# First query tile normed ahead of the others, first set's y stored by slot and gathered, last shared products block by block

## The diff under test

Three things. (1) The norm of the first query tile is taken by itself: its statistics, inverse root and application come before those of tiles 1 to 3, which are applied and transposed in steps 0 and 1 of the attention; the statistics of the second batch move from step 0 to step 1. (2) The first set's y is stored by slot, in three plain DMAs that ScalarE issues after tiles 3, 7 and 12, into y_slots_dram, and six indirect gathers (three query tiles, two experts each) bring it into y_in; GpSimd issues them when all three stores have landed, ahead of the scatters of the second set. The 13 scatters of the first set and its plain reload are gone. (3) The last shared down products go through the four blocks of the hidden layer one by one, each as soon as it is squared, instead of after all four.

```diff
-Y_BEFORE = 12
+Y_STORES = ((0, 4), (4, 8), (8, TILES[0]))
...
+        y_slots_dram = nc.dram_tensor("y_slots_dram", (TILES[0] * P, D), F32).ap()
...
-        X_BANK = (6, 7, 4, 5)
+        X_BANK = (6, 7, 6, 7)
...
-        def load_y(eng, b, k):
-            eng.wait_ge(y_out[b], 16 * TILES[b])
+        def load_y(eng, k):
+            eng.wait_ge(y_out, 16 * TILES[1])
             rows_k = rows_of(y_dram[k * B * S:(k + 1) * B * S, :])
-            if b == 0:
-                eng.dma_start(y_in[0][:, k, :, :], rows_k[:, 0, 0:SETS[0][1], :]).then_inc(y_in_done[0], 16)
-            else:
-                eng.dma_start(y_in[1][:, k, TB - SETS[0][1]:, :], rows_k[:, 1, :, :]).then_inc(y_in_done[1], 16)
-                eng.dma_start(y_in[1][:, k, 0:TB - SETS[0][1], :], rows_k[:, 0, SETS[0][1]:TB, :])\
-                   .then_inc(y_in_done[1], 16)
+            eng.dma_start(y_in[1][:, k, TB - SETS[0][1]:, :], rows_k[:, 1, :, :]).then_inc(y_in_done[1], 16)
+            eng.dma_start(y_in[1][:, k, 0:TB - SETS[0][1], :], rows_k[:, 0, SETS[0][1]:TB, :])\
+               .then_inc(y_in_done[1], 16)
...
-                    if n_th == Y_BEFORE:
-                        for k in range(TOPK):
-                            load_y(sp, 0, k)
...
-            def root_inverse(i, which, g):
+            def root_inverse(i, first, last):
 
                 pool.wait_ge(var_ready, i + 1)
-                pool.tensor_tensor(rstd[:, which, g * TB:(g + 1) * TB], var_eps[:, which, g * TB:(g + 1) * TB],
-                                   minus_half[:, :], ALU.pow).then_inc(rstd_ready, 1)
+                pool.tensor_tensor(rstd[:, 0, first:last], var_eps[:, 0, first:last],
+                                   minus_half[:, 0:last - first], ALU.pow).then_inc(rstd_ready, 1)
...
-            root_inverse(0, 0, 0)
-            mask_to_bias(0, 1)
-            mask_to_bias(1, TB)
             pool.memset(vblk_t[:, :, :, SK:SKP], 0.0).then_inc(const_ready, 1)
             pool.memset(prob_n[:, :, :, SK:SKP], 0.0).then_inc(const_ready, 1)
             link(pool.memset(head_rows[:, :, :], 1.0))
                                     base=0, pattern=[[P, CH], [-SKP, UH]], channel_multiplier=1))
             link(pool.affine_select(out=head_rows[:, :, :], in_=head_rows[:, :, :], compare_op=ALU.is_ge, fill=0.0,
                                     base=SKP - 1, pattern=[[-P, CH], [SKP, UH]], channel_multiplier=-1))
+            root_inverse(0, 0, 1)
+            mask_to_bias(0, 1)
+            mask_to_bias(1, TB)
+            root_inverse(1, 1, TB)
...
-            root_inverse(1, 0, 1)
+            root_inverse(2, TB, NT)
...
-            for i in range(NTILE):
+            pool.wait_ge(y_stored, 16 * len(Y_STORES))
+            for q in range(split):
+                for k in range(TOPK):
+                    pool.indirect_dma_start(
+                        out=y_in[0][:, k, q, :], out_offset=None, in_=y_slots_dram,
+                        in_offset=bass.IndirectOffsetOnAxis(ap=slot[:, k, q:q + 1], axis=0)).then_inc(y_in_done[0], 16)
+            for i in range(TILE0[1], NTILE):
                 pool.wait_ge(y_read, i + 1)
                 pool.indirect_dma_start(
                     out=y_dram, out_offset=bass.IndirectOffsetOnAxis(ap=xg[:, i, ID:ID + 1].bitcast(U32), axis=0),
                     in_=y_sb[:, i % YSLOTS, :], in_offset=None, bounds_check=TOPK * B * S - 1, oob_is_err=False)\
-                    .then_inc(y_out[place(i)[0]], 16)
+                    .then_inc(y_out, 16)
...
-            for t in range(TB):
+            def read_x(t):
                 act.wait_ge(xt_done, t + 1)
                 act.activation(xn_t[:, 0, t * P:(t + 1) * P], ps[:, X_BANK[t], 0:P], ACT.Copy).then_inc(xn_read, 1)
+            read_x(0)
+            read_x(1)
...
                 exps(k)
+                if k == 0:
+                    read_x(2)
+                    read_x(3)
...
                 if i == YSLOTS:
-                    act.wait_ge(y_out[0], 16 * TILES[0])
+                    act.wait_ge(y_stored, 16 * len(Y_STORES))
                 act.activation(y_sb[:, i % YSLOTS, :], ps[:, Y_BANK[i % 2], 0:D], ACT.Copy,
                                scale=xg[:, i, WT:WT + 1]).then_inc(y_read, 1)
+                for first, last in Y_STORES:
+                    if i == last - 1:
+                        act.wait_ge(y_read, last)
+                        act.dma_start(y_slots_dram.rearrange("(i p) d -> p i d", p=P)[:, first:last, :],
+                                      y_sb[:, first:last, :]).then_inc(y_stored, 16)
...
+            def norm_stats(first, last):
+                for t in range(first, last):
+                    ins = dve.bn_stats(stats[:, 0, t, :], x_sb[:, t, :])
+                link(ins)
+                for t in range(first, last):
+                    ins = dve.bn_aggr(mv[:, 0, t, :], stats[:, 0, t, :])
+                link(ins)
+                dve.tensor_scalar(var_eps[:, 0, first:last], mv[:, 0, first:last, 1], EPS, None, ALU.add)\
+                    .then_inc(var_ready, 1)
+            def norm_apply(i, first, last):
                 dve.wait_ge(rstd_ready, i + 1)
-                for t in range(g * TB, (g + 1) * TB):
-                    dve.tensor_scalar(dst[:, t, :], src[:, t, :], mv[:, which, t, 0:1],
-                                      rstd[:, which, t:t + 1], ALU.subtract, ALU.mult).then_inc(xn_ready, 1)
+                for t in range(first, last):
+                    dve.tensor_scalar(xn[:, t, :], x_sb[:, t, :], mv[:, 0, t, 0:1],
+                                      rstd[:, 0, t:t + 1], ALU.subtract, ALU.mult).then_inc(xn_ready, 1)
...
-            layer_norm_stats(0, x_sb, 0)
+            norm_stats(0, 1)
...
+            norm_apply(0, 0, 1)
             key_blocks(0)
-            layer_norm_apply(0, 0, x_sb, xn, 0)
+            norm_stats(1, TB)
             key_blocks(1)
...
                 scores_max(k)
+                if k == 0:
+                    norm_apply(1, 1, 2)
                 if k == ROUTED:
                     read_ranks(0)
                     count_extra(0)
                 if k >= QLAG and k % 2 == 0:
                     residual(q)
                 if k == 0:
+                    norm_apply(1, 2, TB)
+                if k == 1:
                     dve.wait_ge(x_in[1], 16)
-                    layer_norm_stats(0, x_sb, 1)
+                    norm_stats(TB, NT)
                 if k == 2:
-                    layer_norm_apply(1, 0, x_sb, xn, 1)
+                    norm_apply(2, TB, NT)
...
-            keep_warm(3)
+            keep_warm(1)
 
             def transpose_x(t):
                 pe.wait_ge(xn_ready, t + 1)
-                if X_BANK[t] == PROB_BANK:
-                    pe.wait_ge(k_read, 1)
-                if X_BANK[t] == KQ_BANK:
-                    pe.wait_ge(kblk_ready, B)
+                at_least(pe, xn_read, t - 1)
...
-                pe.wait_ge(xn_read, 2)
+                pe.wait_ge(xn_read, TB)
...
             transpose_x(0)
-            keep_warm(1)
-            transpose_x(1)
...
                 if k == 0:
-                    pe.wait_ge(xn_read, TB)
+                    pe.wait_ge(kblk_ready, B)
...
                 if k == 1:
-                    transpose_x(2)
-                    transpose_x(3)
+                    for t in range(1, TB):
+                        transpose_x(t)
...
-            def down_shared(b, first, last):
+            def down_shared(first, last):
                 if first == 0:
-                    pe.wait_ge(square_done, first_shared(b) + FT)
-                    if b == 0:
-                        pe.wait_ge(pt_read, NU)
-                    else:
-                        pe.wait_ge(base_done, 1)
-                        pe.wait_ge(xgt_read, NG)
+                    pe.wait_ge(square_done, FT)
+                    pe.wait_ge(pt_read, NU)
                 for t in range(first, last):
                     for f in range(FT):
-                        ins = pe.matmul(shared_ps(b, t),
-                                        lhsT=hid[:, (first_shared(b) + f) % HSLOTS, t * P:(t + 1) * P],
+                        ins = pe.matmul(shared_ps(0, t), lhsT=hid[:, f % HSLOTS, t * P:(t + 1) * P],
                                         rhs=w[:, 0, FF + f * P:FF + (f + 1) * P], start=(f == 0), stop=(f == FT - 1))
-                if last == TB or b == 1:
+                if last == TB:
                     ins.then_inc(down_done, 1)
+            def down_shared1():
+                pe.wait_ge(base_done, 1)
+                pe.wait_ge(xgt_read, NG)
+                for f in range(FT):
+                    pe.wait_ge(square_done, LAST_BLOCKS + f + 1)
+                    for t in range(TB):
+                        ins = pe.matmul(shared_ps(1, t),
+                                        lhsT=hid[:, (LAST_BLOCKS + f) % HSLOTS, t * P:(t + 1) * P],
```

(29 more changed lines are left out.)

## The program it belongs to

```python
x = x + xattn(ctx, ctx, layernorm(x), mask, Wv, Wk, Wq, Wo, bo)   # x: 2 x 512 x 128, ctx: 2 x 77 x 128, 16 heads of 8
x = x + ffn(layernorm(x), router_w, w_fc, w_proj, shared_fc, shared_proj)

def xattn(...):                       # per batch and head
    energy = where(mask == 0, -1e20, q @ k.T)
    return softmax(energy / sqrt(128)) @ v, heads joined, @ Wo.T + bo

def ffn(flat):                        # 1024 tokens of 128
    probs = softmax(flat @ router_w.T)            # 8 experts
    topk_p, topk_i = top_k(probs, 2)
    combine = topk_p / sum(topk_p), at topk_i
    out = sum over e of mlp(flat, w_fc[e], w_proj[e]) * combine[:, e]
    return out + mlp(flat, shared_fc, shared_proj)

def mlp(x, w_fc, w_proj):             # 128 -> 512 -> 128, all float32
    return square(relu(x @ w_fc.T)) @ w_proj.T
```

## The kernel as it stood

| | before |
|---|---|
| median of 3 runs | 162.79 us (160.14 to 162.94) |
| the profiled execution: time, span | 161.39 us, 159.4 us |
| mean granted TensorE clock | 0.954 of full speed |
| busy TensorE | 139.1 us (87%) |
| busy VectorE, ScalarE | 83.7 us (53%), 73.6 us (46%) |
| busy GpSimd | 72.3 us (45%) |
| 16 indirect sends into slots_dram | 16.3 us, 1020 ns each |
| 30 indirect scatters into y_dram | 30.1 us, 1004 ns each |

### Profiler output for the unedited kernel

One profiled execution on the slowest core, in us unless ns is written; L12 is line 12 of the kernel. 1 busy time (PEld: TensorE's weight loads), 2 busy tenths in 40 slices (PEclk: granted clock), 3 DMA queues, 4 the chain that ended last, 5 costly groups with the idle time before them and its releaser, 6 DMA issues.

```text
span 159.4 us, 3039 instructions
## 1 busy us (share of the span) xinstructions
PE 139.1 (87%) x1030; PEld 115.2 (72%) x1030; DVE 83.7 (53%) x218; ACT 73.6 (46%) x154; POOL 72.3 (45%) x125
## 2 busy tenths in 40 slices
PE   6798999999879899999999453899999999999690
PEld 2436876777558676849999342799999999998280
DVE  1879976777776776477941100513333333731624
ACT  3146565466356546286142200625565655554500
POOL 4499912202076772220087774534445454555400
PEclk9999999999999999999999975559999999999998
DMA  4843794895000114958211129801876310820052
GB/s 104 279 148 132 220 268 134 218 255 182 33 4 0 34 55 135 257 190 225 95 34 51 51 66 309 267 27 39 267 234 170 138 37 15 269 78 25 0 165 82
DMA packets 15246, 21.08 MB, mean 132 GB/s; under 512 B 1890, under 2 KB 11238, under 8 KB 15232
## 3 DMA queue, kind: packets, MB, share of 16 engines
q1 hardware_dynamic: 13184, 18.28, 40.2%
q0 software_dynamic: 1472, 2.14, 4.1%
q10 hardware_dynamic: 576, 0.47, 0.9%
HBM read 16.20 MB, written 5.60 MB: 137 GB/s over the span
## 4 chain that ended last, share of the span: by engine, by line
PE 54%; DVE 12%; POOL 9%; another core or an unknown queue 6%; issue 6%; DMA 6%; ACT 5%; POOLq 0%; ACTq 0%; DVEq 0%
PE ps L1185 17%; PE ps L1198 17%; PE ps L1049 6%; POOL slots_dram L525 3%; DVE s_max L735 3%; PE ps L1023 2%; PE ps L1155 2%; DMA g_area<-y_dram 2%; POOL rstd L408 2%; PE ps L1170 2%; DMA small_sb<-small 2%; ACT rows L592 2%; ACT n_area L627 2%; DMA y_dram<-x_area,g_area 1%
## 5 line engine op out<-in xcount | busy, mean ns | idle before, releaser
L886 DVE TENSOR_TENSOR hid<-n_area 128x512 f32<-128x512 f32 x38 | 26.3, 693 | 49.0 <-ACT n_area L627 29.4
L540 POOL DMA_INDIRECT y_dram<-x_area,g_area x30 | 30.1, 1004 | 27.0 <-ACT x_area L643 20.8
L627 ACT ACTIVATE n_area<-ps 128x512 f32<-128x512 f32 x38 | 22.7, 597 | 31.9 <-PE ps L1185 20.6
L1198 PE MATMUL ps<-w,hid 128*128 128x128 f32 x128 | 19.4, 301 | 3.5 <-ACT x_area L643 2.9
L525 POOL DMA_INDIRECT slots_dram<-rows,slot x16 | 16.3, 1020 | 13.5 <-DVE rows L807 8.1
L1198 PEld LDWEIGHTS ps<-w,hid 128*128 128x128 f32 x128 | 17.7, 214 | 4.0 <-issue 3.1
L1185 PE MATMUL ps<-v_area,p_area 128*128 128x128 f32 x112 | 17.5, 297 | 3.1 <-issue 3.1
L1049 PE MATMUL ps<-v_area,p_area 128*128 128x72 f32 x160 | 19.9, 271 | 0.0
L1049 PEld LDWEIGHTS ps<-v_area,p_area 128*128 128x128 f32 x160 | 19.1, 192 | 0.1
L1185 PEld LDWEIGHTS ps<-v_area,p_area 128*128 128x128 f32 x112 | 16.2, 214 | 3.6 <-issue 3.5
L1185 PE MATMUL ps<-v_area,w 128*128 128x128 f32 x128 | 17.5, 277 | 0.8 <-issue 0.7
(11 more groups left out here) (147 smaller groups left out, 173.4 us busy)
## 6 DMA issues: line engine op xcount, KB each, us to landing
p_area<-w_all SPq DMA_DIRECT2D x14, 512.0 KB, 4.5
w<-w_all SPq DMA_DIRECT2D x9, 512.0 KB, 3.9
g_area<-slots_dram SPq DMA_DIRECT2D x7, 264.0 KB, 3.3
slots_dram<-empty SPq DMA_DIRECT2D x1, 1122.0 KB, 8.6
slots_dram<-empty SPq DMA_DIRECT2D x1, 858.0 KB, 7.6
x_area<-x SPq DMA_DIRECT2D x2, 256.0 KB, 3.3
y_dram<-x_area,g_area POOLq DMA_INDIRECT x30
g_area<-y_dram SPq DMA_DIRECT2D x2, 192.0 KB
```

The costliest lines, as they stand in the source:

```text
L540: pool.indirect_dma_start(out=y_dram, out_offset=bass.IndirectOffsetOnAxis(ap=xg[:, i, ID:ID + 1].bitcast(U32), axis=0), in_=y_sb[:, i % Y ...
L627: act.activation(r[:, u % RSLOTS, :], ps[:, UP_BANK[u % UPBANKS], :], ACT.Relu).then_inc(relu_done, 1)
L886: dve.tensor_tensor(hid[:, u % HSLOTS, :], r[:, u % RSLOTS, :], r[:, u % RSLOTS, :], ALU.mult)\
L1198: last = pe.matmul(ps[:, Y_BANK[i % 2], 0:D], lhsT=hid[:, u % HSLOTS, f * P:(f + 1) * P], rhs=wt[:, FF + f * P:FF + (f + 1) * P], start=(f ...
```

## Forecast, written ahead of the run

The prediction saw a relay wait at the start, a 7.09 us TensorE stall ending at 99.64 us, and a wait for y at the end. Sum: 162.8 - 0.6 - 0.6 = 161.6 us, range 158.6 to 163.6.

## Timing with the edit

Run time went up by 3.6%.

| | before | after |
|---|---|---|
| median of 10 runs each | 163.98 us (160.14 to 173.30) | 169.52 us (165.24 to 182.88) |
| ratio of the undisturbed runs | | 1.036, 95% interval 1.023 to 1.049 |
| the profiled execution: time, span | 161.39 us, 159.4 us | 173.66 us, 171.9 us |
| mean granted TensorE clock in it | 0.954 | 0.880 |
| start of the first expert's up products | 72.1 us | 80.5 us |

The change makes the kernel slower, by 3.6%. Some executions of either kernel show a lower granted clock and take longer; the ratio leaves them out, and since the profiled execution of the changed kernel is one of them (mean clock 0.880, lower than in eight of its other eleven), its 8.4 us of delay up to 80.5 us are not the price of the change. Granted clock 1.00 is 2.4 GHz and 0.50 is 1.2 GHz.

What follows compares the result with a forecast made beforehand.

Steps and rivals of the forecast that it cites:

- the moved y does not bind where it stands: from 106 us on TensorE runs without gaps: First set's y, stored by slot and gathered: nothing waits for it from 106 us on, so 0 us.
- The term of 0.6 us for a shorter old stall: Stall of 7.09 us ending at 99.64 us, slow clock after: fewer scatter transfers could shorten it, 0.6 us gained.
- the start gains 0.6 us, carried through the attention: First attention relay: one tile's statistics in front and the second batch's moved later gain 0.6 us, carried through TensorE's attention work.
- block by block at the end: 0 us: Last shared down products: ending 2 to 3 us earlier, they meet the same wait for y, so 0 us.
- The strongest way to slower: Stores and gathers meet second-set loads; stall drawn out by half, slow clock longer: about 167 us; any slower outcome 0.08.

## Review

### Why the prediction was wrong

The prediction was 161.6 us, a gain of 1.2 us on 162.8, with a chance of 0.08 for slower by over 2%. Measured was a loss of 3.6% (2.3 to 4.9%).

**The main cause is a row of indirect DMAs on GpSimd.** The six gathers wait for the third store, at 125 us in the profile, and meanwhile the second set's scatters pile up behind them; so twelve indirect DMAs go out about 1.28 us apart from 125.08 to 140.17 us. TensorE falls to 1.78 us of work in the 4 us from 136 on, ScalarE and VectorE wait too, and the half clock follows. Two experiments show it. The first compares two forms of the changed kernel, both with fillers (matmuls of zeros in TensorE's waits at the start, which keep its clock up): replacing the six gathers by six plain loads on SyncE's queue, which leave out the permutation by token, moved the ratio to before from 1.020 to 0.968, 8.3 us. The second takes the kernel before and only holds its scatters back until ten y are ready, with no gather and no store by slot: twelve scatters then went out in a row and a hole came 7.5 us after the first of them, while the hole after the sends shrank. The rows and TensorE's gaps of 0.3 us and more, one profiled execution each:

| kernel | indirect DMAs in a row, us | TensorE's gaps, first to last (sum), us | first expert's up product to the end, us |
|---|---|---|---|
| before | 14, 79.5 to 97.6 | 88.9 to 101.0 (7.3) | 87.3 |
| changed, sends | 10, 87.8 to 100.8 | 97.3 to 101.5 (3.9) | 91.4 |
| changed, gathers and scatters | 12, 125.1 to 140.2 | 132.9 to 141.6 (4.4) | |
| the y part of the change alone, sends | 10, 91.9 to 105.3 | 105.7 to 107.0 (1.3) | 85.9 |
| the same, gathers and scatters | 12, 124.5 to 139.6 | 132.6 to 142.1 (2.6) | |
| the start and the end of the change alone | 16, 84.8 to 106.0 | 98.6 to 109.2 (5.7) | 84.9 |
| before with its scatters held back, sends | 10, 79.3 to 92.5 | 88.8 to 94.3 (3.1) | 91.0 |
| the same, scatters | 12, 102.0 to 117.2 | 109.5 to 120.5 (6.7) | |
| changed, plain loads for the gathers | 10, 97.7 to 110.8 | 107.1 to 112.6 (3.2) | 79.3 |
| changed, fillers, sends | 10, 93.1 to 106.0 | 102.6 to 106.7 (3.9) | 89.9 |
| the same, gathers and scatters | 12, 129.0 to 144.5 | 138.7 to 145.6 (3.3) | |
| changed, fillers and plain loads | 10, 80.8 to 93.7 | 90.5 to 94.4 (3.4) | 79.8 |

The two kernels in which no row is longer than ten, both with plain loads, take 79 to 80 us in the last column, all the others 85 to 91. The length of a row alone does not set its price: by both columns the row of sixteen cost less than that of fourteen.

By what means the row holds the others up was not found. Traffic is not needed for it: from 132 to 144 us of the changed kernel the DMA share was 0.18 and less. Nor is the loading of instructions: in the kernel before, no transfer of the instruction queues stands between 78 and 102 us, which holds the whole hole. The Trainium skill, page "Runtime: NRT & Kernel Launch", section "Instruction fetch mechanics", says that engines fetch code in blocks by DMA and that crossing a block is mostly hidden. The trace agrees for this hole: the last 16 KB block before it came at 76.2 us and the next at 102.8 us, when TensorE was at work again.

**The step "the moved y does not bind where it stands: from 106 us on TensorE runs without gaps"** failed; it put the gathers at 0 us. It looked at who waits for y (nobody) and not at what the gathers do to the rhythm of GpSimd, whose scatters had 0.81 us of idle between them and no longer do. The prediction did say of the old stall that no row put it down to the scatters; the rows of GpSimd in that stretch, ten sends and four scatters 0.30 us apart, were not read. From the timeline of the kernel before:

```profile
91.43 0.96 POOL L525 DMA_INDIRECT slots_dram<-rows,slot  x1 [0.30 <-issue]
92.69 1.01 POOL L540 DMA_INDIRECT y_dram<-x_area,g_area  x1 [0.30 <-issue]
...
93.03 1.67 PE L1198 MATMUL ps<-w,hid 128*128 128x128 f32 x8 [2.91 <-ACT x_area L643]
```

**The term of 0.6 us for a shorter old stall** had the sign right and was too small. The old stall was the same thing as the new hole. It did shrink, from 7.3 to 3.9 us of TensorE's gaps, since no scatters follow the sends. The changed kernel with fillers and plain loads, which keeps this gain and has no second row, is 3.2% faster than before, and its time from the first expert's up product to the end is 7.5 us shorter. The gathers spent the gain again: with the y part of the change alone the kernel took 0.4% more than before (from 0.2% less to 1.1% more).

**The step "the start gains 0.6 us, carried through the attention"** failed in sign. The first maximum came at 8.34 us and not at 9.55, as meant. But the norm of the second tile now stands between maximum and subtraction, on the path, and took 1.15 us there, against 0.38 us for the first tile. The subtraction so began at 10.13 us, only 0.25 us earlier than before, and the second exponential at 15.35 us, against 14.16, part of it at the half clock. The timeline of the kernel after:

```profile
5.90 0.38 DVE L720 TENSOR_SCALAR x_area<-x_area,mv,rstd 128x128 f32<-128x128 f32 x1 [0.60 <-POOL rstd L400]
...
8.90 2.41 POOL L445 TENSOR_TENSOR vblk_t<-v_t,half_mask 128x616 f32<-128x616 f32 x2
9.05 1.15 DVE L720 TENSOR_SCALAR x_area<-x_area,mv,rstd 128x128 f32<-128x128 f32 x1
10.13 0.79 DVE L762 TENSOR_TENSOR p_area<-ps,s_max 128x616 f32<-128x616 f32 x1
...
10.26 0.33 PE L993 MATMUL ps<-ident,x_area 128*128 128x128 f32 x1 [0.88 <-DVE x_area L720]
```

It ends, at 10.20 us, about when the first of the two GpSimd operations begun at 8.90 us should end (half of their 2.41 us gives 10.1). The Trainium skill, page "SBUF — State Buffer", section "Who interferes with whom", says that such a VectorE operation can need a port pair shared with GpSimd, and that whoever issues first keeps it for the whole instruction; the order and length of these rows agree, no run tested it.

TensorE waits for that tile, 0.88 us and then 0.85 us for the next ones. It was busy 2.27 us of the 4 us from 8 on, against 3.59 before, and the granted clock fell from 2.4 to 1.2 GHz at about 11 us. In the profiles the fall came in all three kernels with the new start and no fillers and at that place in none of the five others. The half clock lasted from 7 to 44 us, so the price varies. With the start and the end changed alone the kernel took 1.6% more, and in its profile the first expert's up product came 5.4 us later than before, with 7 us of half clock. With fillers in TensorE's waits the changed kernel went from 1.036 to 1.020, by intervals that overlap. With fillers and plain loads the clock stayed full to 95 us, and the first expert's up product still came at 73.4 us against 72.1: even with the clock held the new start, fillers included, lost 1.3 us in place of gaining 0.6.

**The step "block by block at the end: 0 us"** holds: the first add of shared products is done at 165.9 us and y lands at 167.2, so y still decides, and from the start of the last sums with y 4.6 us pass to the end, as before.

**The strongest way to slower** was named as the stores and gathers meeting the second set's loads. The time it gave, 167 us, is near what came (3.6% on 162.8 is 168.7), but by luck, for the mechanism was another one. The stores did meet the loads of weights: the third took 5.7 us to land, at DMA shares of 0.7 to 1.0 up to 125 us. But TensorE had no gap there. The hole came when all those loads were over, by 126.1 us, at a share of 0.18 and less.

**What stays open.** The y part alone costs 0.4%, the start and the end alone 1.6%, together 3.6%; the intervals reach over the missing 1.6 points. With fillers, the kernel is still at 1.020 and not at 1.004, the ratio of the y part alone. The profiles, one execution each, point to both places: 1.3 us at the start, as above, and from the first expert's up product to the end 89.9 us against 85.9, with the same two rows of ten and twelve. Why rows of one length cost 7.2 us of gaps in the one kernel and 3.9 in the other was not found. Neither was the row shortened with the gathers still indirect.

### What to carry to other kernels

Before a wait is put in front of a queue of indirect DMAs, count how many of them will then go out in a row: at about 1.3 us apart, in most of the rows here TensorE began to stand 7 to 10 us after the first, until about the end of the row. The same scatters with 0.8 us or more of idle between them made no hole, and neither did plain loads on another queue. The cost is hard to see beforehand: in the kernel before, the chain that ended last put its hole down to another core or an unknown queue, and only GpSimd's own rows show the row of DMAs. And moving work to the front of a relay gains nothing if TensorE then waits elsewhere: look for the new waits of TensorE; fillers in them kept its clock at 2.4 GHz here from 8 to 16 us.

### What the runs showed of the hardware that was not expected

- Beside each of twelve rows of ten to sixteen indirect DMAs on GpSimd, in eight profiles, TensorE had gaps, in most of them with ScalarE and VectorE idle too. The gaps began 7.4 to 9.7 us after the first DMA in ten of the rows and 13.7 and 13.8 us after it in the other two, and ended 0.2 to 3.5 us after the last, at DMA shares from 0.07 (114 to 117 us with the scatters held back) to 1.08 (96 to 100 us before). Six sends from 50.7 to 59.5 us with small operations between them, in the kernel before, made no such hole.
- A 128x128 float32 tensor_scalar took 0.33 to 1.30 us in the changed kernel, the long ones while GpSimd worked on SBUF.
- After the fall at 11 us the clock stayed at 1.2 GHz for 7, 20 and 44 us in three profiles, with TensorE at work nearly all that time. In the profiles of two kernels (the y part alone; the changed kernel with fillers) it also stayed there from 50 or 51 us to 81 or 82 us, with TensorE busy 29.0 us of the 29 from 51 on in the first.
